# Cross-attention and experts on eight cores: shift of the latents in PSUM, 128-row gate spreading, and all expert weights split during attention

### What does this kernel compute?

```python
x = x + attention(ctx, layernorm(x), cond)      # 16 heads of 64; keys: context and latents
def attention(x, latents, shift, scale):
    x = layer_norm(x); lat = layer_norm(latents) * (1 + scale) + shift
    q = lat @ Wq.T
    k, v = split(concat(x, lat) @ Wkv.T)        # 1601 + 256 keys
    return softmax(q k^T / 8) v @ Wo.T
x = x + ffn(layernorm(x))
def ffn(x):
    top_vals, top_idx = top_k(x @ router_w.T, 2)              # of 16 experts
    w_full = scatter(sigmoid(top_vals), top_idx)              # tokens x 16
    gate, up = split(x @ gate_up_w[e])                        # each e, 128 wide
    moe = sum_e w_full[:, e] * ((silu(gate) * up) @ down_w[e])
    shared = (silu(x @ sg.T) * (x @ su.T)) @ sd.T             # 256 wide
    return moe + shared
```

### Which lines change?

- In the pairs: the latents' shift is computed in the PSUM bank, in one go right after the shift (an own semaphore, `shift_set`, releases the first scores); the queries' high parts are written by VectorE in place of ScalarE, and from pair 3 on the low parts follow one step later; the last keys' weights move from steps 10 and 11 of pair 2 to 3 and 4; two more low parts of the last pair go to VectorE (`LATE_LOWS`); the wait of ScalarE's exponentials on the low part three tiles before (whose buffer they reuse) counts those of VectorE too.
- All 18 units are split inside the loop of pairs 1 to 7; the late eight get their high and low parts in the space of the projections.
- After attention: the last projection begins with its first half while the last sums are copied, one token tile at a time; fillers run on TensorE between the steps; the tokens' high parts come straight from PSUM; unit 0 goes ahead of the router.
- Experts: the gates' weights and the spreader have 128 rows where there were 64 (the rest is zero); gates run 7 units ahead (were 5), spreading 4; three `gated` and five `product` buffers (were two each); the last two units' down products are accumulated in the tokens' orientation on top of the sum turned back.

```diff
-SPLIT_SLOTS = {1: 2, 2: 2, 3: 1, 4: 2, 5: 2, 6: 1}
-SPLIT_HIGH_AT = 3
-SPLIT_LOW_AT = 6
-SPLIT_AT = [(p, i) for p, n in SPLIT_SLOTS.items() for i in range(n)]
-LAG = 5
+SPLIT_STEPS = {1: (3, 4, 6), 2: (6, 8), 3: (3, 4), 4: (3, 4), 5: (3,), 6: (1, 3, 5, 7), 7: (1, 3, 4, 6)}
+SPLIT_AT = [(p, k) for p, steps in SPLIT_STEPS.items() for k in steps]
+LAG = 7
+SPREAD_LEAD = 4
 HIGH_LEAD = 3
 RH = 6
+GATE_BANKS = SBANKS
+RG = 3
+RPROD = 5
+WHOLE = UNITS - 2
+SPREAD_UNITS = 8
 BATCH = KT * D // (3 * HE)
 READY = 2 * BATCH
-IDLE_SPLITS = 4
-LATE_STEPS = [2 * i for i in range(UNITS - READY - IDLE_SPLITS)]
-W2 = 64
+LATE = UNITS - READY
+SPREADER_TILE = (PAIRS - 1) * KT + 13
+W2 = P
+WARM = (9, 4, 2)
...
-LATENT_SHIFT = 5
-LATE_LOWS = (NT - 3, NT - 1)
+LATE_LOWS = (NT - 13, NT - 9, NT - 3, NT - 1)
...
-        at[10].append(("wk", 0, 2))
-        at[11].append(("wk", 1, 2))
+        at[3].append(("wk", 0, 2))
+        at[4].append(("wk", 1, 2))
...
+        late_split = projections[:, 0:2 * LATE * 3 * HE].rearrange("p (s u n) -> p s u n", s=2, n=3 * HE)
...
-        spreader = wk_all[0:W2].rearrange("p s h t d -> p (s h t) d")[:, 0:E, :]
+        spreaders = [part[:].rearrange("p s (t d) -> p (s t) d", d=D) for part in (g_hi[PAIRS % 2], g_lo[PAIRS % 2])]
+        def spreader(e):
+            return spreaders[e // SPREAD_UNITS][:, e % SPREAD_UNITS, :]
...
-        gated, product = buffers[:, 0:2], buffers[:, 2:4]
+        gated, product = buffers[:, 0:RG], buffers[:, RG:RG + RPROD]
...
+            act.wait_ge(values_done, PAIRS * KT + RP)
+            last = o_sb[(PAIRS - 1) % 2][:, 1, :].rearrange("p (h t d) -> p h t d", h=2, d=P)
+            for t in range(QT):
+                nc.scalar.activation(last[:, :, t, :], o_ps[:, 1, :].rearrange("p (h t d) -> p h t d", h=2, d=P)[:, :, t, :],
+                                     ACT.Copy).then_inc(last_copied, 1)
...
-            act.wait_ge(late_in, 16)
-            act.wait_ge(values_done, NT + RP)
-            for u in range(READY, UNITS):
-                nc.scalar.activation(w_hi(u), w_raw(u), ACT.Copy).then_inc(late_high, 1)
             for t in range(QT):
-                c = slice(t * P, t * P + P)
-                act.wait_ge(y_copied, t + 1)
-                nc.scalar.activation(y_hi[:, c], y_t[:, c], ACT.Copy).then_inc(y_high, 1)
+                i, n = TURNS.turn(("yt", t))
+                act.wait_ge(filled[i], n)
+                nc.scalar.activation(y_hi[:, t * P:t * P + P], misc[:, i, 0:P], ACT.Copy).then_inc(y_high, 1)
...
+            def queries_high(p):
+                i, n = TURNS.turn(("q", p))
+                dve.wait_ge(filled[i], n)
+                for h in range(2):
+                    for rows in HEAD:
+                        ins = nc.vector.tensor_copy(q_hi[rows, SX * h:SX * h + SX], misc[HEAD[h], i, 0:SX])
+                ins.then_inc(q_hi_done, 1)
...
-                nc.vector.tensor_copy(g_hi[p % 2][0:1, 0, :], misc[0:1, i, :]).then_inc(emptied[i], 1)
-            def latent_shift(p, step):
-                row, hi, lo = g_hi[p % 2][0:1, 0, :], g_hi[p % 2][0:1, 1, :], g_lo[p % 2][0:1, 1, :]
-                if step == 0:
-                    i, n = TURNS.taken(("shift", p))
-                    dve.wait_ge(emptied[i], n)
-                else:
-                    dve.wait_ge(latent_shift_steps, 4 * p + step)
-                if step == 0:
-                    ins = nc.vector.tensor_tensor(shifted[:], row.bitcast(F32), hi.bitcast(F32), ALU.add)
-                elif step == 1:
-                    ins = nc.vector.tensor_tensor(shifted[:], shifted[:], lo.bitcast(F32), ALU.add)
-                elif step == 2:
-                    ins = nc.vector.tensor_copy(hi, shifted[:])
-                else:
-                    ins = nc.vector.tensor_tensor(lo, shifted[:], hi.bitcast(F32), ALU.subtract)
-                ins.then_inc(latent_shift_steps, 1)
+                nc.vector.tensor_copy(g_hi[p % 2][0:1, 0, :], misc[0:1, i, :]).then_inc(shift_set, 1)
+            def latent_shift(p):
+                i, n = TURNS.turn(("shift", p))
+                row, hi, lo = misc[0:1, i, :], g_hi[p % 2][0:1, 1, :], g_lo[p % 2][0:1, 1, :]
+                chain(nc.vector.tensor_tensor(row, row, hi.bitcast(F32), ALU.add))
+                chain(nc.vector.tensor_tensor(row, row, lo.bitcast(F32), ALU.add))
+                chain(nc.vector.tensor_copy(hi, row))
+                nc.vector.tensor_tensor(lo, row, hi.bitcast(F32), ALU.subtract).then_inc(emptied[i], 1)
...
+                            queries_high(u[1])
+                            if u[1] <= 2:
+                                queries_low(u[1])
...
+                            if 2 < u[1] + 1 < PAIRS:
+                                queries_low(u[1] + 1)
+                            latent_shift(u[1])
...
+                    if p * KT + k == SPREADER_TILE:
+                        dve.wait_ge(scores_done, (PAIRS - 1) * KT)
+                        chain(nc.vector.tensor_tensor(pattern[:], ident[:, 0:E], ident[:, 32:32 + E], ALU.add))
+                        for i in range(2):
+                            ins = nc.vector.tensor_copy(spreaders[i], pattern[:, SPREAD_UNITS * i:SPREAD_UNITS * (i + 1), None].to_broadcast([P, SPREAD_UNITS, P]))
...
+                nc.vector.tensor_tensor(y_lo[:, c], misc[:, i, 0:P], y_hi[:, c].bitcast(F32), ALU.subtract).then_inc(y_split, 1)
+                nc.vector.tensor_copy(y_t[:, c], misc[:, i, 0:P]).then_inc(y_copied, 1)
...
+            def project_last():
+                p = PAIRS - 1
+                o = o_sb[p % 2]
+                pe.wait_ge(o_read[0], p + 2)
+                for t in range(QT):
+                    i, n = TURNS.turn(("final", p, t))
+                    pe.wait_ge(emptied[i], n)
+                for s, m in enumerate((m1, m2)):
+                    for t in range(QT):
+                        i, n = TURNS.turn(("final", p, t))
+                        if s == 1:
+                            pe.wait_ge(last_copied, t + 1)
+                        for h in range(2):
+                            c = slice(h * SX + t * P, h * SX + t * P + P)
+                            ins = mm(misc[:, i, h * (D + 1):(h + 1) * (D + 1)], o[:, s, c], m[:, 2 * p + h, :],
+                                     start=s == 0 and h == 0, stop=s == 1 and h == 1)
+                        if s == 1:
+                            ins.then_inc(filled[i], 1)
...
+            project_last()
+            pe.wait_ge(o_read[0], PAIRS + 1)
+            keep_busy(WARM[0], 0)
             for t in range(QT):
                 pe.wait_ge(normed, t + 1)
                 use(("yt", t), lambda m: nc.tensor.transpose(m[:, 0:P], y[:, t, :], ident[:]))
+                keep_busy(WARM[1 + t], 0)
...
+                mm(spread_bank(u), spreader(u - SHARED), weight_t[:], start=True, stop=True).then_inc(spread_done, 1)
...
+            def turn_total():
+                written(("total",))
+                for t in range(QT):
+                    i, n = TURNS.turn(("back", t))
+                    pe.wait_ge(emptied[i], n)
+                    mm(misc[:, i, 0:D], sum_t[:, t * P:t * P + P], ident[:], start=True, stop=False)
+            def down_turned(u):
+                pe.wait_ge(low_done, u + 1)
+                w = slice(2 * HE, 3 * HE)
+                for t in range(QT):
+                    i, n = TURNS.turn(("back", t))
+                    c = slice(t * P, t * P + P)
+                    ins = split_product(misc[:, i, 0:D], hidden_hi[:, u % RH, c], hidden_lo[:, u % RH, c],
+                                        w_hi(u)[:, w], w_lo(u)[:, w], False, u == UNITS - 1)
+                    if u == UNITS - 1:
+                        ins.then_inc(filled[i], 1)
+                if u < UNITS - 1:
+                    ins.then_inc(down_done, 1)
...
+            gate_up(0)
+            pe.wait_ge(y_copied, QT)
+            pe.wait_ge(router_in, 16)
+            use(("logits",), route)
+            for u in range(1, LAG - 1):
                 gate_up(u)
             pe.wait_ge(weights_done, 1)
-            use(("wt",), lambda m: turned(lambda t: weight[:, t, :], QT)(m[0:W2]))
+            use(("wt",), turned(lambda t: weight[:, t, :], QT))
+            gate_up(LAG - 1)
             pe.wait_ge(spreader_set, 1)
-            gate_up(SBANKS)
             written(("wt",))
-            for u in range(SHARED, LAG - 1):
+            for u in range(SHARED, SPREAD_LEAD):
                 spread(u)
-            for u in range(SBANKS + 1, LAG):
-                gate_up(u)
             for u in range(UNITS):
                 if u + LAG < UNITS:
                     gate_up(u + LAG)
-                if u + LAG - 1 < UNITS:
-                    spread(u + LAG - 1)
-                down(u)
-            written(("total",))
-            use(("back",), turned(lambda t: sum_t[:, t * P:t * P + P], QT))
+                if u + SPREAD_LEAD < UNITS:
+                    spread(u + SPREAD_LEAD)
+                if u < WHOLE:
```

(150 more changed lines are left out.)

59 lines of the change are left out of this document (13 added, 46 removed).

### Where does the old version spend its time?

The page is one execution under the profiler, slowest core; times in us unless marked ns, Lnnn a source line. Parts: engine busy times, 40 slices in busy tenths (PEclk is TensorE's granted clock), DMA queues, the critical chain, the costliest instruction groups (busy, mean ns, idle before and its releaser), DMA issues.

```text
span 309.5 us, 4443 instructions; the slowest of 8 cores (306.8 to 309.5 us)
## 1 busy us (share of the span) xinstructions
PE 288.1 (93%) x1444; PEld 230.8 (75%) x1444; DVE 197.7 (64%) x424; ACT 204.1 (66%) x418; POOL 202.1 (65%) x213
## 2 busy tenths in 40 slices
PE   8499899999999999999999989998999999769995
PEld 6386577778877887788678868876886887558883
DVE  5487447956683587558835964593568947376752
ACT  2595696587577757874776578567855867835442
POOL 3388486456866686567677766876677788364443
PEclk9899999999999999999999999999999999969999
DMA  7701710000000000003000000000000000000000
GB/s 146 250 2 21 267 45 0 2 0 0 2 0 1 2 1 0 0 2 127 0 3 1 2 0 0 0 2 1 0 2 1 0 2 1 0 0 2 1 1 19
DMA packets 2406, 7.02 MB, mean 23 GB/s; under 512 B 525, under 2 KB 1230, under 8 KB 2254
## 3 DMA queue, kind: packets, MB, share of 16 engines
q1 hardware_dynamic: 1950, 6.60, 6.7%
q10 hardware_dynamic: 432, 0.13, 0.3%
HBM read 6.60 MB, written 0.13 MB: 22 GB/s over the span
## 4 chain that ended last, share of the span: by engine, by line
PE 73%; DVE 15%; ACT 4%; DMA 3%; issue 2%; POOL 1%; ACTq 0%; POOLq 0%; DVEq 0%
PE score L1000 10%; PE score L1002 9%; PE score L1001 9%; DVE part_max L763 8%; PE o_ps L1000 7%; PE o_ps L1002 7%; PE o_ps L1001 7%; PE misc L1071 5%; DMA early<-in_wq_t 3%; DVE shifted L785 3%; PE misc L1134 2%; PE misc L1133 2%; PE o_ps L1022 2%; PE misc L1000 2%; PE o_ps L1249 2%
## 5 line engine op out<-in xcount | busy, mean ns | idle before, releaser
L476 POOL TENSOR_TENSOR p_lo<-p,p_hi 128x512 fp32r<-128x512 f32 (+1 forms) x118 | 152.7, 1297 | 67.0 <-ACT p_hi L558 51.0
L557 ACT ACTIVATE p<-score 128x512 f32<-128x512 f32 (+1 forms) x120 | 72.3, 603 | 67.5 <-PE score L1002 67.2
L763 DVE TENSOR_REDUCE part_max<-misc 128x1 f32<-128x464 f32 (+1 forms) x128 | 76.1, 632 | 17.0 <-PE misc L1071 16.3
L558 ACT ACTIVATE p_hi<-score 128x512 fp32r<-128x512 f32 (+1 forms) x120 | 71.7, 598 | 0.0
L1000 PE MATMUL score<-g_hi,keys_split 128*128 128x512 f32 (+1 forms) x120 | 48.5, 404 | 5.7 <-DVE g_lo L791 2.2
L1000 PE MATMUL o_ps<-p_hi,keys_split 128*128 128x512 f32 (+1 forms) x120 | 48.9, 407 | 0.0
L1002 PE MATMUL o_ps<-p_lo,keys_split 128*128 128x512 f32 (+1 forms) x120 | 47.4, 395 | 0.0
L1002 PE MATMUL score<-g_lo,keys_split 128*128 128x512 f32 (+1 forms) x120 | 47.4, 395 | 0.0
L1001 PE MATMUL o_ps<-p_hi,keys_split 128*128 128x512 f32 (+1 forms) x120 | 47.2, 394 | 0.0
L1001 PE MATMUL score<-g_hi,keys_split 128*128 128x512 f32 (+1 forms) x120 | 47.1, 393 | 0.0
L1071 PE MATMUL misc<-keys_split,g_hi 128*128 128x464 f32 x96 | 33.9, 409 | 0.0
(11 more groups left out here) (199 smaller groups left out, 493.7 us busy)
## 6 DMA issues: line engine op xcount, KB each, us to landing
early<-in_units SPq DMA_DIRECT2D x2, 960.0 KB, 4.8
early<-in_units SPq DMA_DIRECT2D x1, 1536.0 KB, 7.4
early<-in_ctx SPq DMA_DIRECT2D x2, 384.0 KB, 4.3
early<-in_wv SPq DMA_DIRECT2D x1, 512.0 KB, 8.0
early<-in_wo_t SPq DMA_DIRECT2D x1, 512.0 KB, 10.1
early<-in_wk_t SPq DMA_DIRECT2D x1, 448.0 KB, 10.7
early<-in_wq_t SPq DMA_DIRECT2D x1, 448.0 KB, 11.2
x_in<-in_x SPq DMA_DIRECT2D x1, 128.0 KB, 2.4
```

What stands on the lines that cost most here:

```text
L476: nc.gpsimd.tensor_tensor(p_lo[0:k, n % RP, :], p32[0:k, n % R32, :], p_hi[0:k, n % RP, :].bitcast(F32), ALU.subtract).then_inc(lows_done, 1)
L557: nc.scalar.activation(p32[0:k, n % R32, :], score[0:k, n % SBANKS, :], ACT.Exp)
L558: nc.scalar.activation(p_hi[0:k, n % RP, :], score[0:k, n % SBANKS, :], ACT.Exp).then_inc(exps_done, 1)
L763: nc.vector.tensor_reduce(part_max[:, j // 4, j % 4:j % 4 + 1], misc[:, i, 0:width], AX.X, ALU.max).then_inc(emptied[i], 1)
```

### What were the times without the change?

| | |
|---|---|
| measured time | 310.71 us (median of 3, 310.25 to 310.85) |
| profiled execution | 311.32 us; span of its slowest core 309.5 us, of the others 306.8 to 307.6 us |
| granted TensorE clock, mean | 0.980 to 0.994 by core |
| busy, share of the span | TensorE 93%, VectorE 64%, ScalarE 66%, GpSimd 65% |
| attention pairs | from about 42 to 267 us, some 28 us a pair |
| after the last values | 42 us |
| chain that ended last | TensorE 73%, VectorE 15%, ScalarE 4% |

### Did it help?

New time over old: 0.9694, so faster.

The changed kernel takes 301.12 us (median of 4 runs, 300.32 to 302.18) against 310.48 us before (4 runs): ratio 0.9694, 95% interval 0.9669 to 0.972, some 9.4 us faster. The span of the slowest core is 298.5 us (profiled execution 300.32 us) where it was 309.5; die medians are 298.0 and 297.8 us where they were 307.0 and 307.3.

What follows compares the result with a forecast made beforehand. After attention, TensorE's own matmuls and the hand-overs to them were taken to set the end. Sum: −6 + 1 − 2 − 1.3 − 0.7 − 1.1 + 1 = −9.1 us, from 310.7 to 301.6 us, range 298.8 to 304.2.

Steps and rivals of the forecast that it cites:

- the pairs of heads: Attention pairs: the earlier latents' shift removes 2.2 us of waits, half counted back for splits; 1.1 us less.
- the part after attention: Behind the last value: 6, 2, 1.3 and 0.7 us less, with 1 us back for other engines and 1 for banks.
- 0.31 us twice: Expert loop: the gate-spreading matmul and the next one show 0.31 us each; with 128-row gates both should cost 0.12.
- the prediction's main step: Expert loop: 128-row gates save 0.39 us in each of 16 units, 6 us; VectorE and GpSimd may take back 1.
- the prize: Attention pairs: taking the latents' shift earlier can remove its 2.2 us of TensorE waits.
- the new splits: Attention pairs: eight more units split, about 1 us of GpSimd and 0.4 of ScalarE each; half the shift's gain counted back.
- From the last value to the first gate matmul: After attention: table load and late splits leave this 8.8 us path, projection starts earlier, router follows unit 0; 2 us less.
- The clock: Before the first spread: fillers hold up a clock of 0.62; 18 gate matmuls take 0.12, not 0.19 us; 1.3 less.
- the banks: Gate matmuls: three score banks limit how far they run ahead while VectorE routes; 1 us back.
- The end: End of the kernel: the turned-back sum saves about 0.7 us.
- The rival: Loop splits delay low parts 0.7 us at each of 18 units, 128-row gates still cost 0.31: 312 us; slower 0.02.

### Why the total was right, and the steps were not

The prediction gave 301.6 us and the kernel takes 301.1. Two of its errors cancel: it gave the pairs of heads 1.1 us and the part after attention 8.0; on core 5 they gave 3.7 and 5.4. That the total came so close is luck.

**Main cause.** Some 4.6 of the 9 us come from spreading the gates over 128 rows. With only this matmul put back on 64 rows the changed kernel took 306.4 us (ratio 0.984 against 0.969) and a unit 1.57 us in place of 1.18. With 128 rows in the old kernel (beside one other part, which acts in attention) the stretch after the last value fell from 42.6 to 38.0 us. Among 64-row and 128-row matmuls the gaps between starts are 0.12 us, but 0.21, 0.31 and 0.22 around the 64-row one: 0.39 us more a unit, or about 0.19 for each of the two changes of the number of rows. The prediction had read this as 0.31 us twice, from the chain's rows; the sum is the same. That was the prediction's main step, 6 us less 1 that other engines would take back, and it holds. All other changes behind the last value are worth only 0.8 us together: with 64 rows in the changed kernel that stretch took 41.8 us, against 42.6 before. The Trainium skill's TensorEngine Tiling (Array Packing), section Key Properties, says that changing the tiling mode drains TensorE. The trace agrees, as far as 64 rows among 128 are such a change, with those 0.39 us for two changes.

The shares do not add up to the gain. Taken back in the changed kernel, the early shift in PSUM costs 9.1 us (310.3 against 301.1), yet the pairs of heads as a whole gained only 3.7: beside the other parts of the change a late shift costs more than it did before (4.5 us of waits for its low row on core 2, against 2.1 in the old kernel). Why was not isolated.

**The pairs, 3.7 us and not 1.1.** The prediction read the waits for the latents' shift, 2.2 us in six, as the prize and gave half back to the new splits. Both sizes were wrong.
- The prize was larger. Pairs 1 and 3 to 5 fell by 1.34 to 1.64 us each and pair 6 by 1.0, together 6.7 us. A second wait, 2.0 us in four for the exponentials' high part, stood in the same list and was left out of the sum. In pair 4 it was tied to within 0.06 us with the shift's copy for the next pair.
- In pairs 3 to 5 two things took both away. One is the latents' shift, early and on a PSUM row. With it late, in four steps and in SBUF again, the kernel took 310.3 us and these pairs 28.3 each; with it early but in SBUF, 305.8 us and 28.6, in place of 27.7. So in these pairs early alone was worth nothing; in SBUF it gained only in pairs 1, 2, 6 and 7. A late shift on a PSUM row was not run. The other is the queries' low parts behind the shift. With the early shift alone a wait of 1.05 us for the shift's copy took the place of the old ones and pairs 4 and 5 stayed at 29.0 us; with the low parts moved too they took 27.7 us, as after the whole change. The queries' high parts on VectorE did nothing: with them back on ScalarE the kernel took 301.1 us.
- The splits did not cost what was feared. Pair 6, with four units split in it after the change, takes 27.32 us, and 27.37 with one in the old kernel with the early shift; pair 7, with four where there were none, takes 20.36 and 20.35 us.
- Other things gave back 3 us. Pair 0 is 1.7 us longer, with a wait of 1.2 us for the maxima's result. Pair 2 is 0.35 us longer though its stops went: TensorE waits 1.2 us for the low parts of the keys' weights at their new steps. In the last pair the two steps behind the context's tiles take 1.0 us more (2.03 for 1.03), with a wait of 0.8 us for a low part that VectorE makes. What lengthens pair 0 is, by elimination, a part of the change that the list of it leaves out: in pair 0 the queries of pair 2 move from step 11 to step 9.

```diff
-        at[11 if p == 0 else 9].append(("q", p + 2))
+        at[9].append(("q", p + 2))
```

VectorE on core 2, before and after: the queries' parts now stand ahead of the last two maxima, and the maxima's result (`neg_max`) comes 2.4 us later. Before the change the queries' low parts began at 64.36, behind it.

```profile
61.43 0.17 DVE L768 TENSOR_REDUCE neg_max<-part_max 128x4 fp32r<-128x16 f32 x1
```

```profile
59.09 1.72 DVE L753 CAST q_hi<-misc 64x256 fp32r<-64x256 f32 x4
60.85 1.73 DVE L745 TENSOR_TENSOR q_lo<-misc,q_hi 64x256 fp32r<-64x256 f32 x4
...
63.84 0.17 DVE L783 TENSOR_REDUCE neg_max<-part_max 128x4 fp32r<-128x16 f32 x1
```

Every kernel that was run with the queries at step 9 has a pair 0 of 35.5 to 35.7 us, the one with the shift in four steps and the one with ScalarE's high parts too; the three with them at step 11 have 33.9, two of these with the early shift. In return pair 1 is spared a wait of 1.1 us for pair 2's low parts: it takes 27.7 us, and 29.1 in the old kernel with the early shift and the low parts moved. The two pairs together take 63.2 us with step 9 and 63.0 with step 11, so the move gained nothing. No run moved it alone.

**After attention, 5.4 us and not 8.0.**
- From the last value to the first gate matmul: 2 us forecast, 9.08 − 7.47 = 1.6 measured.
- The clock: 1.3 us forecast, 1 taken back by the banks. The clock did stay at 1.00. Without the fillers it fell to 0.50 and the tail was 0.8 us longer on one core and 1.7 on another. But the stretch to the first spread grew by 3.0 us on core 5 and 2.2 on core 2, where three more units' gate matmuls (3 × 0.71 us) and the router (0.45) come to 2.6. TensorE stands still there for the multiplications (0.45 and, on core 5, 0.73 us) and for the routing weights (0.55), all on VectorE. The higher clock was won, and most or all of it was waited away.
- The end: 0.7 us forecast from turning the sum ahead of the last two units. It did not show. From the last low part on GpSimd to the last additions core 2 took 304.32 − 302.70 = 1.62 us before and 295.53 − 293.71 = 1.82 after. In the kernel after, timeline of GpSimd and chain of waits on core 2:

```profile
290.91 2.80 POOL L503 TENSOR_TENSOR p_lo<-p,p_hi 128x256 fp32r<-128x256 f32 x4 [0.20 <-ACT p_hi L690]
```

```profile
293.05 0.39 ACT normed L710
293.49 0.71 PE misc L1284 x4
294.20 0.06 PE misc L1005
...
295.53 0.29 DVE acc L980
```

The copy of the sum waits for the down matmuls of unit 15, and these for GpSimd; when the copy and the turning are through (294.20), all low parts have been there for half a microsecond, and twelve matmuls are still to come. The prediction counted the work taken from the end and not that its start is tied to the same slow engine.

**The other side.** The rival, low parts late at every split and 64-row cost for 128-row gates, did not come: the pairs with four splits take 27.32 and 20.36 us and a unit 1.18. The only wait for a low part of the exponentials is the 0.8 us at the last values.

### To carry to other kernels

When two releasers end a wait within a tenth of a microsecond of each other, removing one may give nothing (here pairs stayed at 29.0 us): list everything that the waiting instruction needs, with its end, and move them all. Put a short operation that frees the bottleneck ahead of a long one that frees nothing yet, and then look who holds the shared bank in the meantime. Among matmuls of 128 rows, zero-filling a 64-row one to 128 cost nothing here and spared two changes. Compare the whole order of the steps before and after, not only the parts that you meant to change.

### What did the runs show of the hardware?

- In the changed kernel with the latents' shift early but on SBUF rows, VectorE's one-row operations over 512 elements with both inputs in SBUF took 0.68 us or, beside a busy GpSimd, 1.67; a copy from SBUF took 0.41 or 1.40. With an input in PSUM, as in the changed kernel, they took 0.68 to 0.69 us every time. The Trainium skill's SBUF — State Buffer, section Who interferes with whom, says that a VectorE instruction with two SBUF inputs contends with a GpSimd instruction that reads SBUF, and calls that contention an exclusive lock. The durations agree: they are longer by 1.0 us, less than one of GpSimd's low parts (1.29 us).
- TensorE's granted clock was 0.57 in the 4 us after a single wait of 4.4 us in the middle of attention (the old kernel with the early shift, 128-row gates and the queries' low parts moved, core 2). Without the fillers it was 0.50 after the nearly idle stretch behind the last projection (0.79 us busy in 4).
